# Shared and routed experts of an MoE layer put in one block of the program, with the first expert's tokens turned among the last shared products

## Chip, core and metric

One core of one Trainium2 chip runs one program that holds the whole layer. The metric is device microseconds of one execution. TensorE (PE) multiplies, ScalarE (ACT) and VectorE (DVE) split numbers and work on results, GpSimd (POOL) issues the indirect transfers, SyncE (SP) issues the plain ones.

## What is computed

`x` is 32 x 32 tokens of 512 values. The layer adds two attentions and then a mixture of experts:

```python
x = x + xattn(layernorm(x), ctx, ctx)
x = x + attn(layernorm(x), wq, wk, wv, wo)
h = layernorm(x)
shared_out = swiglu(h, shared_w1, shared_w2)             # FFN 1536, all 1024 tokens
w, idx = top_k(softmax(h @ wg.T), 8)                     # 64 experts, 8 for a token
buf = rows of h by expert, at most 160 for one expert
out_e = swiglu(buf[e], expert_w1[e], expert_w2[e])       # e = 0..63
x = x + shared_out + (the gated rows of out_e, added back at their tokens)
```

Everything is float32. A product is made of three: each operand is split into a high part (rounded to float32r) and a low part (the rest), and high by high, high by low and low by high are summed in PSUM.

## The kernel before

The program is a sequence of blocks (`nc.Block()`), each with a list of instructions for every engine. At the end of a block all engines meet before the next one begins. The first blocks are the two attentions. The change is at the seam between the last two.

**Shared block** (tiles `d_...`). The 12 chunks (`J`) of the shared FFN are gone through twice, for the first and the second 512 tokens, 24 steps `n` in all. PE does `up(n)` (24 matmuls of 512 columns) and, three steps later (`LAG`), `down(n)` (12 matmuls into PSUM banks 4 to 7). After the 24th `down`, PE turns the first expert's tokens: four transposes of `XG` (L1429) and one of `XO` (L1430, the tokens beyond 128), into banks 1 and 2; it increments `xe_psum`. `XG` and `XO` were gathered from DRAM by POOL long before. VectorE adds the shared result to `X` four rows of tiles at a time: `add_shared(0)` in the middle, `add_shared(1)` as its last work in the block (L1240, four instructions, waiting for `dn_done` 24). SP then stores these rows, `store_rows(1)` (L1002). Earlier SP has loaded the first eight units of expert weights into `ring` (L1030). ACT and DVE have already split the first two (`EARLY`) of them, into space of `XSh` and `XSl` (L1106, L1274).

**Routed block** (tiles `e_...`). The weights of an expert are nine units of 1 MB: three steps `b` of a gate, an upper and a down unit. `ring` and `e_more` hold ten units (`R`); from unit 10 on, SP reloads a slot when PE is done with it (L1509). ACT's `high` (L1521) copies a unit to its high part, DVE's `low` (L1601) makes the low part, PE multiplies. Split parts are kept in five places (`HELD`): the two in `XSh`/`XSl` and three in `e_WH`/`e_WL`. Each engine follows an order written out by hand. For the first step it is

```python
# PE
gates_of(0)      # 12 matmuls L1709-1711, waits for xel_done 1
if the expert has more than 128 tokens: over(0)   # 64 small matmuls L1740, PSUM bank 4
uppers_of(0)     # 12 matmuls L1709-1711
turn_tokens(1)   # 5 transposes L1696, L1699
gates_of(1)
# ACT: tokens_high(0), tokens_over(0), high(GATE, 1), high(UPPER, 1), silu(0), ...
# DVE: tokens_low(0), low(GATE, 1), low(UPPER, 1), product(0), ...
```

`tokens_high(0)` (L1554) and `tokens_low(0)` (L1623) split the turned tokens into `e_XEh` and `e_XEl`; `gates_of(0)` cannot begin before. `silu(0)` waits until both stores of shared rows have landed (`so_out` 32), since it writes over `X`. `weigh(e)` scales an expert's result into `X`, and POOL scatters it, adding, into the output. POOL keeps order with a tiny addition on a one-column tile `tick` (`hold`).

The SBUF space of the `d_` tiles is given back at the end of the shared block, and the `e_` tiles lie over it: `e_more`, `e_WH`, `e_WL` first, then `e_GTh`, `e_GTl`, `e_XEh`, `e_XEl`, `e_XEo`.

Of the kernel before, what the change touches and what calls it, by code (L numbers as in the profile page):

```python
# [7 lines left out]
F32R = mybir.dt.float32r  # L8
BF16 = mybir.dt.bfloat16
I32 = mybir.dt.int32  # L10
ALU = mybir.AluOpType
# [3 lines left out]
P = 128  # L15
# [4 lines left out]
G = D // P  # L20
# [99 lines left out]
def program(nc, x, ctx_k, ctx_v, ctx_l, wq, wk, wv, wo, bq, bk, bv, bo, wg, shared, experts, out):  # L120
    root = ExitStack()
    with root:
# [19 lines left out]
        narrow = sb("narrow", [1, NE], I32)  # L142
        unused = sb("unused", [P, 1])
        x_dram = x.rearrange("b s d -> (b s) d").rearrange("(t p) d -> p t d", p=P)
# [11 lines left out]
        with ExitStack() as st:  # L156
# [234 lines left out]
            @block.scalar  # L391
            def _(act):
                copy_tiles(act, ps, XT, small, ln_done, std_ready, xt_psum, xt_copied)

                def copy_turned(b):

                    act.wait_ge(t_done, b + 1)
                    if b >= 2:
                        act.wait_ge(pv_done, b - 1)
                    act.activation(PT[:, b % 2, :, :, :].rearrange("p k g n -> p (k g n)"),  # L400
                                   ps[:, 4:6, :].rearrange("p k n -> p (k n)"), ACT.Copy).then_inc(pt_ready, 1)

# [11 lines left out]
                act.activation(unused[:, :], ident[:, 0:1], ACT.Sqrt)  # L414

# [72 lines left out]
        with ExitStack() as st:  # L488
# [193 lines left out]
            def _(act):  # L682
# [35 lines left out]
                for t in range(TT + 2):  # L718
# [14 lines left out]
                act.activation(unused[:, :], ident[:, 0:1], ACT.Sqrt)  # L733

# [114 lines left out]
        gathered = [sem(f"gathered{i}") for i in range(2)]  # L849
        so_out = sem("so_out")  # L850
        routing = root.enter_context(ExitStack())
# [50 lines left out]
        with ExitStack() as st:  # L902
# [25 lines left out]
            kept = sb("d_kept", [P, 2, NE])  # L928
            tick = sb("d_tick", [P, 1])

# [50 lines left out]

            block = st.enter_context(nc.Block())

# [4 lines left out]
            def h_view(n, part):  # L988

                return ps[:, (2 * n + part) % H_BANKS, :]  # L990

            def gs(n, part):
# [4 lines left out]
            def _(sp):  # L997
                def store_rows(half):

                    tiles = slice(4 * half, 4 * half + 4)  # L1000
                    sp.wait_ge(so_added, 4 * half + 4)
                    sp.dma_start(out_tiles[:, tiles, :], X[:, tiles, :]).then_inc(so_out, 16)  # L1002

# [20 lines left out]
                for i in range(RING):  # L1024
# [5 lines left out]
                    sp.dma_start(ring[:, at * UNIT:(at + 1) * UNIT], source(i)).then_inc(unit_in[i % R], 16)  # L1030
                store_rows(1)
                sp.wait_ge(zero_out, 32)
# [76 lines left out]
            def _(dve):  # L1109
# [124 lines left out]

                def add_shared(half):

                    dve.wait_ge(dn_done, J * half + J)
                    for t in range(4):
                        row = 4 * half + t
                        dve.tensor_tensor(X[:, row, :], X[:, row, :], ps[:, 4 + t, :], ALU.add).then_inc(so_added, 1)  # L1240

                layernorm(dve, X, XN, mv, small, Tally(dve, ln_done), std_ready, xn_ready)
# [6 lines left out]
                for n in range(2 * J):  # L1249
                    if 1 < n + 1 < 2 * J:  # L1250
                        low_up(n + 1)
                    if n == J + LAG:
                        add_shared(0)
                    product(n)
                    low_down(n)
                    low(n)
                    if n == 1:
                        rank()
                    if n == 2:
                        weights_of_chosen()  # L1260
                    if 3 <= n < 6:
                        weight_part(n - 3)
                    if n == 4:
                        split_rank()
                    if 0 <= n - FIRST < NG:
                        onehot(n - FIRST)
                    if n == FIRST + 3:
                        lister.then(dve.scalar_tensor_tensor(slot[:, 1:2], quarter[:, 0:1], -32.0, slot[:, 1:2], ALU.mult, ALU.add))
                        read_lists(0, 4)
                read_lists(4, NE)  # L1270
                for i in range(EARLY):
                    h, l = early_halves(i)
                    dve.wait_ge(hi_done, i + 1)
                    dve.tensor_tensor(l, early_unit(i), h, ALU.subtract).then_inc(lo_done, 1)  # L1274
                add_shared(1)

            @block.gpsimd
            def _(pool):
# [15 lines left out]
                pool.iota(slot[:, :], [[P, 2]], base=T, channel_multiplier=1, **exact).then_inc(consts, 1)  # L1294
                pool.memset(tick[:, :], 0.0).then_inc(consts, 1)
                for k in range(G):
# [4 lines left out]
                pool.wait_ge(list_ready, 2)  # L1301
                pool.tensor_tensor(tick[:, :], tick[:, :], tick[:, :], ALU.add).then_inc(ticked, 1)
                pool.wait_ge(ticked, 1)
# [4 lines left out]
            def _(pe):  # L1308
# [89 lines left out]
                def list_slots(g):  # L1398
# [8 lines left out]
                    last.then_inc(lm_psum, 1)  # L1407

                pe.wait_ge(wg_in, 16)
                for half in range(2):  # L1410
# [4 lines left out]
                for n in range(2 * J + LAG):  # L1415
# [4 lines left out]
                    if 0 <= n - FIRST - 1 < NG:  # L1420
                        list_rows(n - FIRST - 1)
                    if n >= LAG:
                        down(n - LAG)
                    if 0 <= n - FIRST - 1 < NG:
                        list_slots(n - FIRST - 1)
                first_ps, first_over_ps = turned_tokens(0)
                pe.wait_ge(gathered[0], 32)
                for k in range(G):
                    pe.transpose(first_ps[:, k * P:(k + 1) * P], XG[:, 0, k * P:(k + 1) * P], ident[:, :])  # L1429
                pe.transpose(first_over_ps, XO[:, 0, :], ident[:, :]).then_inc(xe_psum, 1)  # L1430

# [3 lines left out]
        with ExitStack() as st:  # L1435
            sb = allocator(st)
            more = sb("e_more", [P, MORE * UNIT])
            WH = sb("e_WH", [P, HELD - EARLY, UNIT], F32R)
            WL = sb("e_WL", [P, HELD - EARLY, UNIT], F32R)
            GTh = sb("e_GTh", [P, 2, G, P], F32R)  # L1440
            GTl = sb("e_GTl", [P, 2, G, P], F32R)
            XEh = sb("e_XEh", [P, 2, G, P], F32R)
            XEl = sb("e_XEl", [P, 2, G, P], F32R)
            XEo = sb("e_XEo", [P, 2, G, CAP2])
# [3 lines left out]
            tick = sb("e_tick", [P, 1])  # L1448

# [35 lines left out]
            y2_ready = sem("e_y2_ready")  # L1485
            ticked = sem("e_ticked")
            added = sem("e_added")
# [7 lines left out]

            block = st.enter_context(nc.Block())

            @block.sync
            def _(sp):
                for i in range(RING, 3 * NP):  # L1500
                    if i >= R:
                        kind, n = ORDER[i - R]
# [9 lines left out]
            def _(act):  # L1512
# [10 lines left out]
                def silu(n):  # L1523
                    act.wait_ge(g_done, n + 1)
                    if n == 0:
                        act.wait_ge(so_out, 32)
                    if n >= 2:
# [35 lines left out]
                def weigh(e):  # L1563

                    act.wait_ge(d_done, NB * e + NB)
                    if e >= 1:
                        act.wait_ge(added, 32 * e)
                    act.activation(Y, down_ps, ACT.Copy, scale=gates[:, e, 0:1]).then_inc(y_ready, 1)
# [27 lines left out]
            def _(dve):  # L1596
# [34 lines left out]

                tokens_low(0)
                low(GATE, 1)
                for n in range(NP):
# [17 lines left out]
            def _(pool):  # L1652
                pool.memset(tick[:, :], 0.0).then_inc(ticked, 1)

                def hold(before):

                    pool.wait_ge(ticked, before)
                    pool.tensor_tensor(tick[:, :], tick[:, :], tick[:, :], ALU.add).then_inc(ticked, 1)  # L1658
                    pool.wait_ge(ticked, before + 1)

                def scatter(e, held):
# [5 lines left out]
                    else:  # L1667
                        pool.wait_ge(so_out, 32)
                    hold(held)
# [18 lines left out]
            def _(pe):  # L1688
# [104 lines left out]
                for e in range(NE):  # L1793
                    now = pe.value_load(narrow[0:1, e:e + 1], min_val=0, max_val=1)
                    for b in range(NB):
# [89 lines left out]
```

## Time and profile before

| | us |
|---|---|
| median of 3 runs | 2461.51 (2460.89 to 2461.97) |
| the profiled execution | 2457.15 |
| its span, first to last instruction | 2455.4 |
| PE busy in the span | 2398.7 (98%) |
| DVE, ACT, POOL busy | 1941.4, 1687.5, 597.8 |
| mean granted TensorE clock | 0.993 of 2.4 GHz |

All times in rows are us from the start of the span, of the profiled execution. A timeline row gives start, duration, engine, line, operation, output <- inputs, number of merged instructions, and in square brackets the idle time of the engine before it with what ended it. The duration of a 512-column matmul in such a row (0.39) is longer than the step from one matmul to the next, because they are pipelined; steps are to be read from the starts.

### The profile page before, as it was taken

The page shows a single profiled execution, that of the slowest core. Times are in us where ns is not written, and L with a number is a line of the kernel's source. Part 1 is how long each engine was busy: PE and PEld are TensorE (multiplying, and loading weights), DVE is VectorE, ACT ScalarE, POOL GpSimd, SP SyncE. Part 2 cuts the span into 40 slices and gives each one's busy share as a digit, 9 for nine tenths or more (in the row PEclk, how much of TensorE's full clock was granted, in tenths as well). Part 3 has the DMA queues.
Part 4 walks back from the last instruction along what each step waited for, and adds up shares of the span by engine and source line. Part 5 has one row for each costly group of instructions (what it writes and reads, how often), then busy time and mean ns, then how long its engine had stood idle before and what let it go on. Part 6 is the DMA issues. An engine that isn't in the chain of part 4 may idle for free.

```text
span 2455.4 us, 50749 instructions
## 1 busy us (share of the span) xinstructions
PE 2398.7 (98%) x20730; PEld 1950.8 (79%) x20730; DVE 1941.4 (79%) x1831; ACT 1687.5 (69%) x2121; POOL 597.8 (24%) x475
## 2 busy tenths in 40 slices
PE   7989899999999999999999999999999999999998
PEld 4667787778888888888888888888888888888886
DVE  6764676667999899989788989988778878866895
ACT  6743433356887788878677878877677767766784
POOL 1210200012322342223223322223222222212221
PEclk9999999999999999999999999999999999999999
DMA  7830232357999999999889989989888878878894
GB/s 269 287 143 2 108 116 89 139 213 303 374 390 354 348 375 389 380 325 376 306 322 348 372 328 380 381 325 357 292 316 322 322 291 325 323 279 293 327 349 137
DMA packets 126018, 716.84 MB, mean 292 GB/s; under 512 B 15584, under 2 KB 23904, under 8 KB 49920
## 3 DMA queue, kind: packets, MB, share of 16 engines
q1 hardware_dynamic: 100096, 670.09, 69.8%
q0 software_dynamic: 25600, 41.96, 8.4%
q8 instruction: 263, 4.31, 0.7%
q14 instruction: 59, 0.48, 0.1%
HBM read 686.49 MB, written 25.49 MB: 290 GB/s over the span
## 4 chain that ended last, share of the span: by engine, by line
PE 78%; issue 0%; POOL 0%; DVE 0%; ACT 0%; ACTq 0%; POOLq 0%; DVEq 0%
PE ps L1709 14%; PE ps L1711 14%; PE ps L1710 14%; PE ps L1787 7%; PE ps L1789 7%; PE ps L1788 7%; PE ps L1740 5%; PE ps L1759 4%; PE ps L1772 3%; PE ps L1696 1%; PE ps L1750 1%; PE ps L1699 0%; POOL out_rows L1672 0%; POOL out_rows L1670 0%; DVE e_XEl L1623 0%
## 5 line engine op out<-in xcount | busy, mean ns | idle before, releaser
L1601 DVE TENSOR_TENSOR e_WL<-ring,e_WH 128x2048 fp32r<-128x2048 f32 x231 | 528.9, 2290 | 118.4 <-ACT e_WH L1521 116.4
L1601 DVE TENSOR_TENSOR XSl<-ring,XSh 128x2048 fp32r<-128x2048 f32 x229 | 524.1, 2289 | 108.6 <-ACT XSh L1521 106.7
L1521 ACT ACTIVATE e_WH<-ring 128x2048 fp32r<-128x2048 f32 x231 | 442.4, 1916 | 54.9 <-PE ps L1711 28.2
L1521 ACT ACTIVATE XSh<-ring 128x2048 fp32r<-128x2048 f32 x229 | 438.7, 1916 | 54.0 <-PE ps L1711 28.6
L1658 POOL TENSOR_TENSOR e_tick<-e_tick 128x1 f32<-128x1 f32 x126 | 112.2, 890 | 1301.0 <-ACT X L1569 1183.7
L1709 PE MATMUL ps<-e_WH,e_XEh 128*128 128x512 f32 x920 | 362.0, 393 | 0.0
L1711 PE MATMUL ps<-e_WH,e_XEl 128*128 128x512 f32 x920 | 358.7, 390 | 0.0
L1710 PE MATMUL ps<-e_WL,e_XEh 128*128 128x512 f32 x920 | 358.2, 389 | 0.0
L1601 DVE TENSOR_TENSOR e_WL<-e_more,e_WH 128x2048 fp32r<-128x2048 f32 x114 | 260.9, 2289 | 53.1 <-ACT e_WH L1521 52.0
L1709 PE MATMUL ps<-XSh,e_XEh 128*128 128x512 f32 x616 | 243.0, 394 | 4.5 <-DVE e_XEl L1623 4.5
L1711 PE MATMUL ps<-XSh,e_XEl 128*128 128x512 f32 x616 | 240.9, 391 | 0.0
L1710 PE MATMUL ps<-XSl,e_XEh 128*128 128x512 f32 x616 | 240.6, 391 | 0.0
L1521 ACT ACTIVATE e_WH<-e_more 128x2048 fp32r<-128x2048 f32 x114 | 218.4, 1916 | 27.6 <-PE ps L1711 14.6
L1711 PEld LDWEIGHTS ps<-e_WH,e_XEl 128*128 128x128 f32 x920 | 172.7, 188 | 36.6
L1710 PEld LDWEIGHTS ps<-e_WL,e_XEh 128*128 128x128 f32 x920 | 172.9, 188 | 34.8
L1709 PEld LDWEIGHTS ps<-e_WH,e_XEh 128*128 128x128 f32 x920 | 172.8, 188 | 34.6
L1787 PE MATMUL ps<-e_WH,e_GTh 128*128 128x512 f32 x460 | 191.0, 415 | 0.0
L1789 PE MATMUL ps<-e_WH,e_GTl 128*128 128x512 f32 x460 | 180.9, 393 | 0.0
L1788 PE MATMUL ps<-e_WL,e_GTh 128*128 128x512 f32 x460 | 179.8, 391 | 0.0
L1672 POOL DMA_INDIRECT out_rows<-X,lists x64 | 174.6, 2729 | 19.5 <-issue 19.5
L1529 ACT ACTIVATE X<-ps 128x512 f32<-128x512 f32 x192 | 115.1, 600 | 63.3 <-PE ps L1711 63.3
L1709 PEld LDWEIGHTS ps<-XSh,e_XEh 128*128 128x128 f32 x616 | 116.1, 189 | 28.2 <-DVE e_XEl L1623 4.7
(247 smaller groups left out, 4486.6 us busy)
## 6 DMA issues: line engine op xcount, KB each, us to landing
ring<-in_experts SPq DMA_DIRECT2D x462, 1024.0 KB, 8.2
e_more<-in_experts SPq DMA_DIRECT2D x114, 1024.0 KB, 8.1
ring<-in_shared SPq DMA_DIRECT2D x12, 1536.0 KB, 6.8
a_K<-in_ctx_k SPq DMA_DIRECT2D x32, 514.0 KB, 4.9
a_V<-in_ctx_v SPq DMA_DIRECT2D x32, 512.0 KB, 6.0
X<-in_x SPq DMA_DIRECT2D x4, 512.0 KB, 5.0
a_VL<-in_ctx_l SPq DMA_DIRECT2D x32, 64.0 KB, 5.1
xn_scratch<-ring SPq DMA_DIRECT2D x1, 2048.0 KB, 8.3
```

Of the source, the lines that this page charges most:

```text
L1521: act.activation(halves(nth)[0], unit(i), ACT.Copy).then_inc(hi_done, 1)
L1529: act.activation(SL[n % 2], gate_ps, ACT.Silu).then_inc(silu_done, 1)
L1601: dve.tensor_tensor(l, unit(place(kind, n)), h, ALU.subtract).then_inc(lo_done, 1)
L1658: pool.tensor_tensor(tick[:, :], tick[:, :], tick[:, :], ALU.add).then_inc(ticked, 1)
L1672: pool.indirect_dma_start(out4, bass.IndirectOffsetOnAxis(lists[:, 1, e, 1:2], 0), Y2, None, compute_op=ALU.add).then_inc(added, 16)
L1709: pe.matmul(dst, h, wh, start=(k == 0), stop=False)
L1710: pe.matmul(dst, h, wl, start=False, stop=False)
L1711: last = pe.matmul(dst, l, wh, start=False, stop=(k == G - 1))
L1740: pe.matmul(over_ps[32 * c:32 * c + 32, kind * P:(kind + 1) * P], XEo[:, e % 2, k, :], w[:, k * D + c * P:k * D + (c + 1) * P], start=(kin ...
L1787: pe.matmul(down_ps, h, wh, start=(b == 0 and j == 0), stop=False)
L1788: pe.matmul(down_ps, h, wl, start=False, stop=False)
L1789: last = pe.matmul(down_ps, l, wh, start=False, stop=(b == NB - 1 and j == G - 1))
```

## The change

The shared and the routed part share one block, so that the engines do not meet between them. Waits take the place of the meeting: SP and ACT wait for `dn_done` 24 before they write into space that the shared part used (SP for `lo_done` 2 too), PE waits for `so_added` 8 before `over(0)`, which writes bank 4, and `weigh(0)` and the first scatter wait for the second store. `so_out` becomes two semaphores, one for each store; `silu(0)` waits for the first alone. The second store is issued by SP after the units 8 and 9. PE turns the first tokens before the last `down` instead of after it. `add_shared(1)` comes behind `tokens_low(0)` on DVE. `XEh`, `XEl` and `XEo` lie ahead of the other `e_` tiles, over `WS`, `RLO` and `RHI` (8 KB a partition) and the first KB of the `d_` tiles; `e_more`, `e_WH` and `e_WL` so lie 9 KB further on. The tile `tick` shares a two-column tile with `unused`.

```diff
-        unused = sb("unused", [P, 1])
+        columns = sb("columns", [P, 2])
+        unused, tick = columns[:, 0:1], columns[:, 1:2]
...
-            block = st.enter_context(nc.Block())      # shared part
+            block = root.enter_context(nc.Block())
...
+            def add_shared(dve, half):
+                dve.wait_ge(dn_done, J * half + J)
+                for t in range(4):
+                    row = 4 * half + t
+                    dve.tensor_tensor(X[:, row, :], X[:, row, :], ps[:, 4 + t, :], ALU.add).then_inc(so_added, 1)
...
-                store_rows(1)                         # SP, shared part
-                add_shared(1)                         # DVE, shared part
...
+                    if n == 2 * J + LAG - 1:          # PE, shared part
+                        first_tokens()
                     if n >= LAG:
                         down(n - LAG)
-                first_ps, first_over_ps = turned_tokens(0)
-                pe.wait_ge(gathered[0], 32)
-                for k in range(G):
-                    pe.transpose(first_ps[:, k * P:(k + 1) * P], XG[:, 0, k * P:(k + 1) * P], ident[:, :])
-                pe.transpose(first_over_ps, XO[:, 0, :], ident[:, :]).then_inc(xe_psum, 1)
...
+            XEh = sb("e_XEh", [P, 2, G, P], F32R)
+            XEl = sb("e_XEl", [P, 2, G, P], F32R)
+            XEo = sb("e_XEo", [P, 2, G, CAP2])
             more = sb("e_more", [P, MORE * UNIT])
...
-            block = st.enter_context(nc.Block())      # routed part
             @block.sync
             def _(sp):
+                sp.wait_ge(dn_done, 2 * J)
+                sp.wait_ge(lo_done, EARLY)
                 for i in range(RING, 3 * NP):
+                    if i == R:
+                        sp.wait_ge(so_added, 8)
+                        sp.dma_start(out_tiles[:, 4:8, :], X[:, 4:8, :]).then_inc(so_out[1], 16)
...
                     if n == 0:
-                        act.wait_ge(so_out, 32)       # silu(0)
+                        act.wait_ge(so_out[0], 16)
...
                 tokens_high(0)
                 tokens_over(0)
+                act.wait_ge(dn_done, 2 * J)
                 high(GATE, 1)
...
                 tokens_low(0)
+                add_shared(dve, 1)
                 low(GATE, 1)
...
-                pool.memset(tick[:, :], 0.0).then_inc(ticked, 1)
...
                         if n == 0:
+                            pe.wait_ge(so_added, 8)
                             with pe.If(now < 1):
                                 over(n)
```

`first_tokens()` holds the removed transposes, with a wait for `gf_done` 24 beside that for the gather (banks 1 and 2 are read by the last shared product of DVE).

## Rows read from the trace of the kernel before

**Rows 1.** The page, part 1: busy time, share of the span, instructions.

```profile
PE 2398.7 (98%) x20730; PEld 1950.8 (79%) x20730; DVE 1941.4 (79%) x1831; ACT 1687.5 (69%) x2121; POOL 597.8 (24%) x475
```

**Rows 2.** Busy time of each engine in stretches: clock, DMA share, GB/s last.

```profile
900.00:1100.00 200.00, 200.00 (x1162) 164.78 (x1161) 180.85 (x138) 163.13 (x180) 61.73 (x42) 1.00 0.98 370
...
1300.00:1500.00 200.00, 199.37 (x1239) 163.84 (x1238) 175.55 (x133) 160.09 (x176) 60.42 (x42) 1.00 0.95 357
```

**Rows 3.** Waits of PE, 535 to 2440: us in total, times, longest.

```profile
PE ps L1759 <- issue: 0.6, 1, 0.6
```

**Rows 4.** Timeline of PE across the seam.

```profile
516.24 0.39 PE L1342 MATMUL ps<-d_DNh,d_GS 128*128 128x512 f32 x1
516.47 0.60 PE L1429 MATMUL ps<-ident,XG 128*128 128x128 f32 x4
516.91 0.27 PE L1430 MATMUL ps<-ident,XO 128*128 128x128 f32 x1
521.67 0.47 PE L1709 MATMUL ps<-XSh,e_XEh 128*128 128x512 f32 x1 [4.49 <-DVE e_XEl L1623]
...
526.18 1.96 PE L1740 MATMUL ps<-ring,e_XEo 128*32 128x128 f32 x64
```

**Rows 5.** Timelines of ACT, DVE and SP across the seam.

```profile
507.68 3.70 ACT L1106 ACTIVATE XSh<-ring 128x2048 fp32r<-128x2048 f32 x2
520.05 0.60 ACT L1554 ACTIVATE e_XEh<-ps 128x512 fp32r<-128x512 f32 x1 [8.66 <-PEq L902]
...
520.70 3.71 ACT L1521 ACTIVATE e_WH<-ring 128x2048 fp32r<-128x2048 f32 x2
526.29 0.60 ACT L1529 ACTIVATE X<-ps 128x512 f32<-128x512 f32 x1 [1.88 <-PE ps L1711]
...
511.06 4.49 DVE L1274 TENSOR_TENSOR XSl<-ring,XSh 128x2048 fp32r<-128x2048 f32 x2
516.67 2.48 DVE L1240 TENSOR_TENSOR X<-X,ps 128x512 f32<-128x512 f32 x4 [1.12 <-PE ps L1342]
520.68 0.69 DVE L1623 TENSOR_TENSOR e_XEl<-ps,e_XEh 128x512 fp32r<-128x512 f32 x1 [1.52 <-ACT e_XEh L1554]
522.64 4.50 DVE L1601 TENSOR_TENSOR e_WL<-ring,e_WH 128x2048 fp32r<-128x2048 f32 x2 [1.27 <-ACT e_WH L1521]
...
519.18 0.40 SPq L1002 DMA_DIRECT2D out_rows<-X  x1
520.03 1.63 SPq L1509 DMA_DIRECT2D e_more<-in_experts  x2
```

**Rows 6.** Busy time of each engine in two stretches at the seam.

```profile
505.40:517.20 11.80, 11.78 (x55) 9.58 (x53) 9.39 (x15) 5.36 (x5) 0.00 (x0) 1.00 0.47 178
...
521.60:525.30 3.70, 3.63 (x9) 2.93 (x10) 2.66 (x2) 2.81 (x2) 1.23 (x2) 0.55 1.02 321
```

**Rows 7.** Timeline of PE: the second turn, then two whole products.

```profile
530.97 0.60 PE L1696 MATMUL ps<-ident,XG 128*128 128x128 f32 x4
...
531.43 0.48 PE L1709 MATMUL ps<-e_WH,e_XEh 128*128 128x512 f32 x1
531.75 0.39 PE L1710 MATMUL ps<-e_WL,e_XEh 128*128 128x512 f32 x1
...
537.08 1.95 PE L1740 MATMUL ps<-ring,e_XEo 128*32 128x128 f32 x64
```

**Rows 8.** Timeline of POOL: the first gather.

```profile
385.82 1.17 POOL L897 DMA_INDIRECT XG<-xn_scratch,lists  x1 [0.30 <-POOL d_tick L1302]
```

**Rows 9.** Waits of the weight loads of PE, 530 to the end.

```profile
PEld ps L1740 <- issue: 17.6, 50, 0.4
```

**Rows 10.** The page, part 5: matmuls by the place of the split weights.

```profile
L1709 PE MATMUL ps<-e_WH,e_XEh 128*128 128x512 f32 x920 | 362.0, 393 | 0.0
...
L1709 PE MATMUL ps<-XSh,e_XEh 128*128 128x512 f32 x616 | 243.0, 394 | 4.5 <-DVE e_XEl L1623 4.5
...
L1787 PE MATMUL ps<-e_WH,e_GTh 128*128 128x512 f32 x460 | 191.0, 415 | 0.0
```

More of the change, by code:

```diff
@@ L413, in _ @@
                 act.wait_ge(ident_ready, 1)
-                act.activation(unused[:, :], ident[:, 0:1], ACT.Sqrt)
+                act.activation(unused, ident[:, 0:1], ACT.Sqrt)
             @block.vector
@@ L732, in _ @@
                         act.activation(S[:, t % 2, :, :], S[:, t % 2, :, :], ACT.Exp, scale=SCALE).then_inc(exp_done, 1)
-                act.activation(unused[:, :], ident[:, 0:1], ACT.Sqrt)
+                act.activation(unused, ident[:, 0:1], ACT.Sqrt)
             @block.vector
@@ L849, in program @@
         gathered = [sem(f"gathered{i}") for i in range(2)]
-        so_out = sem("so_out")
+        so_out = [sem(f"so_out{i}") for i in range(2)]
         routing = root.enter_context(ExitStack())
@@ L928, in program @@
             kept = sb("d_kept", [P, 2, NE])
-            tick = sb("d_tick", [P, 1])
             XN = ring[:, PAIR:PAIR + TT * D].rearrange("p (t d) -> p t d", t=TT)
@@ L1001, in store_rows @@
                     sp.wait_ge(so_added, 4 * half + 4)
-                    sp.dma_start(out_tiles[:, tiles, :], X[:, tiles, :]).then_inc(so_out, 16)
+                    sp.dma_start(out_tiles[:, tiles, :], X[:, tiles, :]).then_inc(so_out[half], 16)
                 sp.dma_start(wgs, wg).then_inc(wg_in, 16)
@@ L1233, in read_lists @@
                     dve.tensor_copy(lists[:, 0, es, :].rearrange("p e w -> p w e"), tok).then_inc(list_ready, 1)
[L1235 to L1240, printed above, removed]
                 layernorm(dve, X, XN, mv, small, Tally(dve, ln_done), std_ready, xn_ready)
@@ L1252, in _ @@
                     if n == J + LAG:
-                        add_shared(0)
+                        add_shared(dve, 0)
                     product(n)
@@ L1294, in _ @@
                 pool.iota(slot[:, :], [[P, 2]], base=T, channel_multiplier=1, **exact).then_inc(consts, 1)
-                pool.memset(tick[:, :], 0.0).then_inc(consts, 1)
+                pool.memset(tick, 0.0).then_inc(consts, 1)
                 for k in range(G):
@@ L1301, in _ @@
                 pool.wait_ge(list_ready, 2)
-                pool.tensor_tensor(tick[:, :], tick[:, :], tick[:, :], ALU.add).then_inc(ticked, 1)
+                pool.tensor_tensor(tick, tick, tick, ALU.add).then_inc(ticked, 1)
                 pool.wait_ge(ticked, 1)
@@ L1407, in list_slots, with first_tokens @@
                     last.then_inc(lm_psum, 1)
+                def first_tokens():
+                    first_ps, first_over_ps = turned_tokens(0)
+                    pe.wait_ge(gathered[0], 32)
+                    pe.wait_ge(gf_done, 2 * J)
+                    for k in range(G):
+                        pe.transpose(first_ps[:, k * P:(k + 1) * P], XG[:, 0, k * P:(k + 1) * P], ident[:, :])
+                    pe.transpose(first_over_ps, XO[:, 0, :], ident[:, :]).then_inc(xe_psum, 1)
                 pe.wait_ge(wg_in, 16)
@@ L1441, in program @@
             GTl = sb("e_GTl", [P, 2, G, P], F32R)
-            XEh = sb("e_XEh", [P, 2, G, P], F32R)
-            XEl = sb("e_XEl", [P, 2, G, P], F32R)
-            XEo = sb("e_XEo", [P, 2, G, CAP2])
             SLo = sb("e_SLo", [P, P])
@@ L1447, in program @@
             GTo = sb("e_GTo", [P, 2, G, CAP2])
-            tick = sb("e_tick", [P, 1])
             SL = [X[:, i, :] for i in range(2)]
@@ L1485, in program @@
             y2_ready = sem("e_y2_ready")
-            ticked = sem("e_ticked")
             added = sem("e_added")
@@ L1567, in weigh @@
                         act.wait_ge(added, 32 * e)
+                    else:
+                        act.wait_ge(so_out[1], 16)
                     act.activation(Y, down_ps, ACT.Copy, scale=gates[:, e, 0:1]).then_inc(y_ready, 1)
@@ L1652, in _ @@
             def _(pool):
-                pool.memset(tick[:, :], 0.0).then_inc(ticked, 1)
                 def hold(before):
                     pool.wait_ge(ticked, before)
-                    pool.tensor_tensor(tick[:, :], tick[:, :], tick[:, :], ALU.add).then_inc(ticked, 1)
+                    pool.tensor_tensor(tick, tick, tick, ALU.add).then_inc(ticked, 1)
                     pool.wait_ge(ticked, before + 1)
@@ L1667, in scatter @@
                     else:
-                        pool.wait_ge(so_out, 32)
+                        pool.wait_ge(so_out[0], 16)
+                        pool.wait_ge(so_out[1], 16)
                     hold(held)
```

## The prediction

> **What bounds the kernel.** I read the busy times first, then stretches of the span, then the waits of PE, then the timeline at the seam. PE is busy for 98% of the span, DVE for 79%, ACT for 69% [rows 1]. That alone could hide a stretch where something else paces. So I look at stretches of the routed part: between 900 and 1100 us PE is busy 200.00 of 200 us, although DMA is at 0.98 there and DVE at 180.85 us; the worst stretch is 1300 to 1500, with 199.37 [rows 2]. From 535 to 2440 the list of PE's waits holds one of 0.6 us that no engine explains, and no wait of any size for a transfer [rows 3]. After the seam PE sets the time: what PE starts earlier, it ends earlier.
>
> At the seam it stops. The last shared matmul starts at 516.24, five transposes follow until 516.91 + 0.27 = 517.18, and the first routed matmul starts at 521.67, after 4.49 us of idleness [rows 4]. What fills them stands in the other engines' rows: DVE adds the shared result, 516.67 + 2.48 = 519.15; SP issues the store at 519.18; all engines meet, and ACT starts its first split at 520.05, DVE the low part at 520.68, ready at 521.37, and PE starts 0.30 later [rows 5]. There is a second loss behind it: from 521.6 to 525.3 the granted clock is 0.55, and 9 matmuls take 3.7 us, where before the idleness it was 1.00 [rows 6]. 0.55 is the lower level, 1.2 GHz, with a little of the upper one.
>
> **The change, step by step.** I count on PE from the start of the last shared matmul to the start of `over(0)` (L1740). Before, that is 526.18 - 516.24 = 9.94 us [rows 4].
>
> *The turn goes ahead of the last `down`.* It removes no instruction. A turn takes 531.43 - 530.97 = 0.46 us, and the first step of large matmuls after it is 531.75 - 531.43 = 0.32 instead of 0.23 [rows 4, 7]: 0.46 + 0.09 = 0.55. So the last shared matmul starts at 516.24 + 0.55 = 516.79. What the turn needs is there: the gather was issued at 385.82 [rows 8], and the last product of DVE lies before its work of 511.06 [rows 5]. `down(23)` begins 11 steps of 0.23 before its last matmul, at 513.7, so the tokens are turned at 514.2.
>
> *`tokens_high(0)` and `tokens_low(0)`.* ACT is free from 507.68 + 3.70 = 511.38, and does 0.60 us from about 514.6. DVE is busy with the early low parts until 511.06 + 4.49 = 515.55, then 0.69: 516.24, and with the 0.30 of a release PE may read at 516.54 [rows 5]. PE wants it at 516.79 + 0.23 = 517.02. The cover is 0.5 us; beyond it each us that DVE is late costs one.
>
> *`gates_of(0)` follows without a gap, at the full clock.* It starts at 517.02 instead of 521.67: 4.65 us. Two whole products in a row take 537.08 - 531.43 = 5.65, so one takes 2.83 [rows 7]; before, this one took 526.18 - 521.67 = 4.51 [rows 4]. The clock gives 4.51 - 2.83 = 1.68. It would be over at 519.85.
>
> *The new wait of PE for `so_added` 8.* It can cost up to its whole lateness. DVE started its additions 516.67 - 516.24 = 0.43 after the start of the last shared matmul [rows 4, 5]; now from 516.79 + 0.43 = 517.22 to 519.70, and with 0.30 PE may go on at 520.00. That is 0.15 after `gates_of(0)`. Behind the wait comes a branch; weight loads at such branches stood idle 17.6 / 50 = 0.35 us each [rows 9], which lies beside running matmuls as long as PE is not waiting. The wait costs 0 if the additions are a little earlier, and 0.15 + 0.35 = 0.5 if the branch comes on top. I take 0.2: `over(0)` at 520.05. Behind it on PE wait `uppers_of(0)` and all that follows, and for that DVE's `product(0)` and SP's first reload; all move with PE.
>
> Sum: 9.94 before; after, 0.23 + 2.83 + 0.2 for the part behind the last shared matmul, and 0.55 for the turn ahead of it, 3.81. The gain is **6.13 us**: 4.65 + 1.68 - 0.2.
>
> *What lies beside it.* ACT's wait for `dn_done` ends at about 517.2. It then makes `high(GATE, 1)` and `high(UPPER, 1)` in 3.71 [rows 5], until 521.0, and `silu(0)` until 521.6. DVE makes `low(GATE, 1)` after its additions, 519.70 to 522.0, and `low(UPPER, 1)` to 524.3 (4.50 for two [rows 5]). PE wants the first at `gates_of(1)`: `over(0)` 1.9, `uppers_of(0)` 2.83 and a turn 0.46 after 520.05, so at 525.3. Cover 3 us. Before it was ready at 522.64 + 2.25 = 524.9 for a use at 531.43, a larger one; that is the term I would look at if PE stops later. `silu(0)` waiting for one store instead of two gives nothing: it was released by the gate product at 526.29, not by the store [rows 5]. SP issues units 8 and 9 at about 517.3 instead of 520.03, since their space comes free with `dn_done`; the store at about 519.8 instead of 519.18 [rows 5]. Behind it on SP waits only the first reload, not due before `uppers_of(0)` ends at 524.8. The store is next needed by `weigh(0)`, tens of us later. POOL has one memset less, and its gather 6 us earlier. All these cost nothing; without cover the store would cost at most what a delayed reload costs, and the ring holds ten units when PE has used none.
>
> *The moved tiles.* The trace has the same product from two places of the split weights: 393 ns from `e_WH`, 394 from `XSh` [rows 10]. Between those places there is no difference to gain or lose; I take 0.
>
> *The code.* The Trainium skill, "Runtime: NRT & Kernel Launch", section "Instruction fetch mechanics", says that instructions are fetched in order in fixed blocks and that a taken branch out of the fetched ones must wait for a fetch. The change moves all of PE's later branches against such blocks. The only unexplained stop of PE in 1905 us is 0.6 us [rows 3], so I let the code move the time by 0.6 to either side, and by nothing in the middle. If the rule struck at `over(0)`, where PE no longer has slack ahead of its branch, the sum would be 5.5 instead of 6.1.
>
> The profiled execution would go from 2457.15 to 2451.0 us, its span from 2455.4 to 2449.3. The median of the runs is 4.36 above the profiled one; I leave that distance alone: 2461.51 - 6.13 = **2455.4 us**. 0.2%, about what a measurement of this kernel can tell from no change, is 4.9 us: faster is below 2456.6. The bounds: no wait (+0.2) and 0.6 from the code give a gain of 6.9, 2454.6; a wait of 0.5 and 0.6 lost give 5.2, 2456.3.
>
> **The rivals.**
>
> *A: the gap closes only in part, and the clock falls all the same.* If DVE is late at the seam, PE stops before `gates_of(0)` or before `over(0)`. The cover is 0.5 us at the first and none at the second. For it: DVE has 4.49 + 0.69 + 2.48 us of work in a row there [rows 5]. Against: 0.15 us late is not 4.49, and at the ordinary branches PE keeps its clock of 1.00 [rows 2]. A stop of 1 us with the 1.68 of the clock given back leaves 6.13 - 1 - 1.68 = 3.5 us: 2458.0.
>
> *B: no change.* The gain is given back downstream. In the stretches with DMA at 0.98 [rows 2] the transfers could be what paces, with PE's short waits hidden in its modelled ends. A start 6 us earlier would then only make PE wait longer. Against: reloads are themselves released by PE's products, so they move with it, and PE's waits name no transfer [rows 3]. 2461.5.
>
> *C: slower.* The moved tiles. `e_WH` and `e_WL` feed 920 x 3 + 460 x 3 = 4140 matmuls [rows 10]. If their new place made each step 1.5 ns longer, the gain would be gone (4140 x 1.5 ns = 6.2 us); from 2.7 ns on the kernel would be slower by over 0.2%. At 3 ns: 12.4 - 6.1 = 6.3 us more, 2467.8. For it, only that the place is new; against, the 1 ns between two places that far apart.
>
> **How the numbers follow.** Forecast 0.66, A 0.15, B 0.12, C 0.07. The forecast case has its own range of 2454.6 to 2456.3, and a small part of it, 0.03, may be measured above 2456.6 because medians of single runs scatter by half a us. Faster is then 0.63; C beyond 0.2% is 0.05; the rest, 0.32, is within 0.2%. For the range I add 1.2 us of scatter below, 2453.4, and go up through A and the lower edge of B, 2460.8. Outside are most of B, C and a tail below, 0.2 together.
>
> **What would show it.** Right: PE without a gap from `down(23)` through `gates_of(0)`, first routed matmul near 517.0, granted clock 1.00 in the stretch behind it, `over(0)` near 520.05, and the rest of the timeline 6.1 us earlier, line by line. Wrong in step one: an idle entry of PE ahead of L1709 released by `e_XEl`. Wrong in the wait: one ahead of L1740 released by the additions, over 0.5 us, or a clock below 1.00 after it. B would show as PE idleness after 530 where there was none, or a shift of L1740 that the last rows don't have. C would show in the mean of L1709 to L1711 from `e_WH`. A wrong figure altogether would come from a difference between the executions, such as another distance between the profiled one and the median.

## The result, and the profile after

The changed kernel took 2452.75 us (median of 7 runs, 2450.47 to 2457.05), the kernel before 2461.51 us (7 runs, 2456.62 to 2463.76). The ratio is 0.9974, 95% interval 0.9963 to 0.9984: 6.4 us less, with 3.9 to 9.1 in the interval. Faster by 0.26%, with 0.16 to 0.37% in the interval. Forecast were 2455.4 us and a gain of 6.13. By the ratio the new time is 2455.1; the median itself lies 0.65 us below the forecast range of 2453.4 to 2460.8. The profiled execution took 2450.86 us, its span was 2449.1.

The busy times of the page after, to be read beside [rows 1]. PE has 2.6 us less. 1.6 of them are the first routed product, which kept PE busy for 4.51 us before and for 2.88 after:

```profile
PE 2396.1 (98%) x20730; PEld 1948.4 (80%) x20730; DVE 1940.4 (79%) x1831; ACT 1687.1 (69%) x2121; POOL 596.9 (24%) x474
```

The timelines of PE, ACT, DVE and SP at the seam of the kernel after. They answer to [rows 4, 5]; the lines of the code have moved (L1340 is the shared product, L1413 and L1414 the turn, L1717 to L1719 the routed product, L1748 `over`, L997 the shared additions):

```profile
511.82 0.39 PE L1340 MATMUL ps<-d_DNh,d_GS 128*128 128x512 f32 x1
512.05 0.60 PE L1413 MATMUL ps<-ident,XG 128*128 128x128 f32 x4
512.49 0.27 PE L1414 MATMUL ps<-ident,XO 128*128 128x128 f32 x1
512.51 0.48 PE L1340 MATMUL ps<-d_DNh,d_GS 128*128 128x512 f32 x1
512.83 0.39 PE L1340 MATMUL ps<-d_DNl,d_GS 128*128 128x512 f32 x1
...
515.13 0.39 PE L1340 MATMUL ps<-d_DNh,d_GS 128*128 128x512 f32 x1
515.35 0.39 PE L1717 MATMUL ps<-XSh,e_XEh 128*128 128x512 f32 x1
...
517.85 0.39 PE L1719 MATMUL ps<-XSh,e_XEl 128*128 128x512 f32 x1
518.33 1.95 PE L1748 MATMUL ps<-ring,e_XEo 128*32 128x128 f32 x64
...
512.80 0.60 ACT L1559 ACTIVATE e_XEh<-ps 128x512 fp32r<-128x512 f32 x1 [3.11 <-PE ps L1414]
...
519.17 0.58 ACT L1534 ACTIVATE X<-ps 128x512 f32<-128x512 f32 x1
...
513.75 0.68 DVE L1631 TENSOR_TENSOR e_XEl<-ps,e_XEh 128x512 fp32r<-128x512 f32 x1
515.55 2.48 DVE L997 TENSOR_TENSOR X<-X,ps 128x512 f32<-128x512 f32 x4 [1.12 <-PE ps L1340]
517.95 4.49 DVE L1609 TENSOR_TENSOR e_WL<-ring,e_WH 128x2048 fp32r<-128x2048 f32 x2
...
515.55 0.81 SPq L1514 DMA_DIRECT2D e_more<-in_experts  x2
518.06 0.40 SPq L1505 DMA_DIRECT2D out_rows<-X  x1
```

PE goes from the shared products at 515.13 into the routed ones at 515.35, one step of 0.22 us, with no idle entry. The only thing left is ahead of `over(0)`: the last product matmul starts at 517.85 and L1748 at 518.33, 0.48 later. At the same place of the kernel before the distance to 526.18 is 0.32:

```profile
525.86 0.40 PE L1711 MATMUL ps<-XSh,e_XEl 128*128 128x512 f32 x1
```

DVE's additions end at 515.55 + 2.48 = 518.03, 0.30 ahead of 518.33, so it is their release that PE waits for.

The stretch from the first routed matmul to `over(0)` of the kernel after has the full clock, where [rows 6] show 0.55. The columns, as there: stretch and its length, busy us of PE, PEld, DVE, ACT and POOL with the number of instructions, granted clock, DMA share, GB/s.

```profile
515.35:518.30 2.95, 2.88 (x13) 2.06 (x11) 2.75 (x5) 2.75 (x2) 0.94 (x1) 1.00 0.81 222
```

**Where the 6.3 us of span come from.** I measure the seam on PE from the end of `down(22)` (start of the next instruction) to the start of `over(0)`. Before, `down(23)` begins 12 steps, 2.72 us, ahead of the turn at 516.47, so at 513.75: the seam is 526.18 - 513.75 = 12.43 us. After, it is 518.33 - 512.05 = 6.28. The seam gives **6.15 us**. The rest lies outside it: everything ahead of the seam was 513.75 - 512.05 = 1.70 shorter in this execution, the way from `over(0)` to the last matmul 1.21 longer (1918.27 and 1919.48, see below), and the last matmul to the end 0.34 longer. 6.15 + 1.70 - 1.21 - 0.34 = 6.30.

The longer way is in the list of PE's waits after, 535 to the end, to be read beside [rows 3]:

```profile
PE ps L1795 <- issue: 1.7, 2, 1.2
PE ps L1767 <- DVE e_GTl L1637: 0.3, 1, 0.3
```

The 1.7 us are two stops that nothing in the profile explains: one of 1.16 us between the four transposes of a product's result (L1767) and the `down` behind them, and one of 0.49 inside a `down`, behind its first three matmuls:

```profile
1120.56 0.60 PE L1767 MATMUL ps<-ident,X 128*128 128x128 f32 x4
1122.32 0.50 PE L1795 MATMUL ps<-e_WH,e_GTh 128*128 128x512 f32 x1 [1.16 <-issue]
...
1675.22 0.40 PE L1797 MATMUL ps<-e_WH,e_GTl 128*128 128x512 f32 x1
1676.11 0.50 PE L1795 MATMUL ps<-e_WH,e_GTh 128*128 128x512 f32 x1 [0.49 <-issue]
```

### The profile page after: what moved, and what is told of

The parts are those of the page before. It is cut to its first block, busy times and chain, and to the rows that moved or that the text cites. A ratio compares the mean times of both kernels' runs of the same rounds, so it can differ in the third digit from the quotient of the medians.

```text
span 2449.1 us, 50741 instructions
## 1 busy us (share of the span) xinstructions
PE 2396.1 (98%) x20730; PEld 1948.4 (80%) x20730; DVE 1940.4 (79%) x1831; ACT 1687.1 (69%) x2121; POOL 596.9 (24%) x474
## 4 chain that ended last, share of the span: by engine, by line
PE 86%; DVE 1%; ACT 0%; issue 0%; POOL 0%; ACTq 0%; DVEq 0%; POOLq 0%
PE ps L1717 14%; PE ps L1719 14%; PE ps L1718 14%; PE ps L1340 7%; PE ps L1795 7%; PE ps L1797 7%; PE ps L1796 7%; PE ps L1748 5%; PE ps L1767 4%; PE ps L1780 3%; PE ps L1704 1%; PE ps L1758 1%; PE ps L1707 0%; PE ps L1313 0%; PE ps L1390 0%
## 5 line engine op out<-in xcount | busy, mean ns | idle before, releaser
L1665 POOL TENSOR_TENSOR columns<-columns 128x1 f32<-128x1 f32 x126 | 112.5, 893 | 1424.0 <-ACT X L1576 1223.8
L1717 PE MATMUL ps<-e_WH,e_XEh 128*128 128x512 f32 x920 | 361.9, 393 | 0.0
L1719 PE MATMUL ps<-e_WH,e_XEl 128*128 128x512 f32 x920 | 358.6, 390 | 0.0
L1717 PE MATMUL ps<-XSh,e_XEh 128*128 128x512 f32 x616 | 242.3, 393 | 0.0
L1719 PE MATMUL ps<-XSh,e_XEl 128*128 128x512 f32 x616 | 240.1, 390 | 0.0
L1719 PEld LDWEIGHTS ps<-e_WH,e_XEl 128*128 128x128 f32 x920 | 172.7, 188 | 36.6
L1717 PEld LDWEIGHTS ps<-e_WH,e_XEh 128*128 128x128 f32 x920 | 172.7, 188 | 34.7
L1719 PEld LDWEIGHTS ps<-XSh,e_XEl 128*128 128x128 f32 x616 | 115.6, 188 | 24.5
```

Source lines behind the costliest of these rows:

```text
L1717: pe.matmul(dst, h, wh, start=(k == 0), stop=False)
L1719: last = pe.matmul(dst, l, wh, start=False, stop=(k == G - 1))
```

## The experiments

Twelve more runs were made, of ten kernels (tick_own and shift32_again are the same, and after_again is the kernel after). For each the seam and the way from `over(0)` to PE's last matmul, both from the trace of its profiled execution, and that way less the stops that the list of PE's waits names:

| kernel | seam | way | way less stops | time of the profiled run |
|---|---|---|---|---|
| before | 12.43 | 1918.27 | 1917.4 | 2457.15 |
| after | 6.28 | 1919.48 | 1917.5 | 2450.86 |
| turn_only | 12.85 | 1919.87 | 1917.3 | 2460.37 |
| late_turn | 7.80 | 1919.73 | 1917.4 | 2454.14 |
| add_first | 11.18 | 1919.51 | 1917.3 | 2458.73 |
| bank_wait | 6.11 | 1917.90 | 1916.7 | 2452.01 |
| both_stores | 6.28 | 1925.51 | 1918.7 | 2465.15 |
| more_turns | 10.21 | 1919.11 | 1917.3 | 2455.15 |
| place_only | 12.39 | 1920.09 | 1917.1 | 2458.69 |
| tick_own | 6.28 | 1920.21 | 1918.3 | 2452.32 |
| shift32_again | 6.28 | 1920.78 | 1918.2 | 2456.40 |
| shift64 | 6.29 | 1918.38 | 1915.4 | 2450.99 |
| shift96 | 6.28 | 1917.41 | 1914.7 | 2450.36 |
| after_again | 6.28 | 1919.80 | 1917.5 | 2455.31 |

(The stops of both_stores include one of 5.81 us, told below.) What lies ahead of the seam is the same work in all of them, and took from 512.05 to 520.58 us. So a single time says little here, and the verdicts rest on the seam, of one traced execution each: it is 12.43 and 12.39 us in the two kernels with the old seam, and 6.28 or 6.29 in all seven executions in which nothing at it differs from the kernel after.

**Which half of the change brings the gain.**

turn_only, the kernel before with the turn ahead of the last `down`:

```diff
+                    if n == 2 * J + LAG - 1:
+                        (wait for the gather and for gf_done 24, then the five transposes)
                     if n >= LAG:
                         down(n - LAG)
...
-                (the five transposes)
```

> The kernel before, two blocks kept, with only the turn put ahead of the last down. The seam is measured on PE from the end of down(22) (start of the next instruction) to the start of over(0): 12.43 us before, 6.28 after. My theory: the meeting of the engines waits for the shared additions, and these now start 0.55 us later, so the turn alone gives nothing and costs 0.55: seam 13.0 us, PE idle about 5 us and the clock again at about half behind it. Rival (the early turn is what brings the gain): seam near 6.3 to 8 us.

late_turn, the kernel after with the turn behind:

```diff
-                    if n == 2 * J + LAG - 1:
-                        first_tokens()
...
+                first_tokens()
```

> The kernel after, one block, with the turn behind the last down again. My theory: ACT and DVE split the turned tokens while PE waits, 1.7 us of idleness; if the clock stays at 1.00 the seam is 7.9 us, so merging alone gives 4.5 of the 6.15; if 1.7 us of idleness is enough for the clock to fall, 9.6 us. Rival (both halves of the change are needed): seam 10 us or more.

add_first, the kernel after with the old order on DVE:

```diff
-                tokens_low(0)
                 add_shared(dve, 1)
+                tokens_low(0)
```

> The kernel after, with the four shared additions of DVE ahead of tokens_low(0), as they were. My theory: PE waits for DVE, first routed matmul 3.6 us later than in after. Seam 9.7 us with the clock at 1.00, 11.3 us if it falls. Rival (the order on DVE does not matter, the meeting was all): seam 6.3 us.

PE at the seam of turn_only with the additions of DVE and the store of SP, then the stretch of its first routed product:

```profile
515.00 0.60 PE L1427 MATMUL ps<-ident,XG 128*128 128x128 f32 x4
...
518.07 0.39 PE L1342 MATMUL ps<-d_DNh,d_GS 128*128 128x512 f32 x1
523.50 0.77 PE L1711 MATMUL ps<-XSh,e_XEh 128*128 128x512 f32 x1 [5.04 <-DVE e_XEl L1625]
...
527.85 1.96 PE L1742 MATMUL ps<-ring,e_XEo 128*32 128x128 f32 x64
...
518.50 2.48 DVE L1240 TENSOR_TENSOR X<-X,ps 128x512 f32<-128x512 f32 x4 [1.69 <-PE ps L1342]
...
521.01 0.40 SPq L1002 DMA_DIRECT2D out_rows<-X  x1
```

```profile
523.50:527.80 4.30, 4.29 (x12) 3.21 (x12) 3.33 (x2) 2.73 (x2) 1.16 (x2) 0.65 1.02 324
```

The same two views of late_turn:

```profile
516.36 0.60 PE L1413 MATMUL ps<-ident,XG 128*128 128x128 f32 x4
...
518.48 0.50 PE L1716 MATMUL ps<-XSh,e_XEh 128*128 128x512 f32 x1 [1.41 <-DVE e_XEl L1630]
...
521.44 1.95 PE L1747 MATMUL ps<-ring,e_XEo 128*32 128x128 f32 x64
```

```profile
518.48:521.40 2.92, 2.92 (x12) 2.18 (x12) 2.92 (x5) 2.92 (x2) 1.05 (x2) 1.00 0.99 410
```

And of add_first, with DVE:

```profile
515.00 0.60 PE L1413 MATMUL ps<-ident,XG 128*128 128x128 f32 x4
...
521.64 0.50 PE L1717 MATMUL ps<-XSh,e_XEh 128*128 128x512 f32 x1 [3.17 <-DVE e_XEl L1631]
...
526.18 1.95 PE L1748 MATMUL ps<-ring,e_XEo 128*32 128x128 f32 x64
...
518.50 2.48 DVE L997 TENSOR_TENSOR X<-X,ps 128x512 f32<-128x512 f32 x4 [1.72 <-PE ps L1340]
520.90 0.68 DVE L1631 TENSOR_TENSOR e_XEl<-ps,e_XEh 128x512 fp32r<-128x512 f32 x1
```

```profile
521.60:525.30 3.70, 3.66 (x10) 2.87 (x11) 3.70 (x2) 0.61 (x1) 0.00 (x0) 0.57 0.96 272
```

The turn alone gave nothing and cost 0.42 us (expected seam 13.0, measured 12.85). What PE waited for came later: the additions start 0.43 behind the last shared matmul, as before, and that matmul is later by the turn; the store and the meeting follow them.

late_turn, the kernel after without the early turn, has a seam of 7.80 us (expected 7.9): 12.43 - 7.80 = 4.63 of the 6.15. That is more than the shorter stop alone, 4.49 - 1.41 = 3.08. PE still idled for 1.41 us, but the clock stayed at 1.00, so 1.55 came with it, most of the 1.68 of the clock. The early turn is worth the remaining 1.52.

In add_first DVE makes the low part of the tokens only behind the additions, at 520.90, although the turn was early. PE idled for 3.17 us, the granted clock fell to 0.57, near the lower level, and the seam was 11.18 (expected 11.3). So the order of `tokens_low(0)` and `add_shared(1)` on DVE decides over 4.90 us of the 6.15. Here and in turn_only the clock is lost with the stop; behind the 1.41 us of late_turn it was not. The rivals of all three runs fell: the early turn does not bring the gain, the late turn does not leave 10 us, and the order on DVE does matter. One block with neither the early turn nor the new order was not run.

**The new wait of PE.** bank_wait, the kernel after with

```diff
-                            pe.wait_ge(so_added, 8)     # ahead of over(0)
+                            pe.wait_ge(so_added, 5)
...
+                            if e == 0:
+                                pe.wait_ge(so_added, 8) # ahead of turn_tokens(1)
```

> The kernel after, where over(0) waits only for the first shared addition (its bank, so_added 5), and turn_tokens(1) for all (so_added 8). My theory: the wait ahead of over(0) cost 0.16 us in the trace of after; seam 6.12 instead of 6.28 us, and the time against before is that of after (ratio 0.997 to 0.998). Rival (the wait costs a branch as well, 0.5 us in all): seam 5.8 us.

PE at its seam, from the turn over the last routed product matmul to `over(0)`:

```profile
514.96 0.60 PE L1413 MATMUL ps<-ident,XG 128*128 128x128 f32 x4
...
520.75 0.39 PE L1719 MATMUL ps<-XSh,e_XEl 128*128 128x512 f32 x1
521.07 1.95 PE L1748 MATMUL ps<-ring,e_XEo 128*32 128x128 f32 x64
```

The step ahead of L1748 is 0.32 instead of 0.48, the seam 6.11 (expected 6.12): the wait had cost 0.17 us, and no branch on top, so the rival of 5.8 fell. The time was 2451.84 us (6 runs), ratio to before 0.9973 (0.9958 to 0.9987). The step is too small to tell this time from that of after.

**The stores.** both_stores is the kernel after with one more line in `silu(0)`:

```diff
                         act.wait_ge(so_out[0], 16)
+                        act.wait_ge(so_out[1], 16)
```

> The kernel after, where silu(0) waits for both stores again. The prediction held this wait to be worth nothing, since in the kernel before it was PE that released silu(0). My theory now: in the merged kernel it counts, because PE comes 6 us earlier and the store does not (issued 6.0 us after the end of down(22), 8.2 us to land): silu(0) at 14.2 us after the end of down(22), while gates_of(1) wants it at 11.5; PE stops 3.6 us ahead of gates_of(1) (0.8 to 6.3 with the shortest and longest landing of the store), and 1.7 us more if the clock falls. Rival (worth nothing): no stop there, the first 20 us of the routed part as in after.

Timelines of PE, ACT and SP, and the stretch behind:

```profile
531.61 0.60 PE L1705 MATMUL ps<-ident,XG 128*128 128x128 f32 x4
532.04 0.27 PE L1708 MATMUL ps<-ident,XO 128*128 128x128 f32 x1
538.12 0.80 PE L1718 MATMUL ps<-e_WH,e_XEh 128*128 128x512 f32 x1 [5.81 <-ACT X L1535]
...
537.47 0.60 ACT L1535 ACTIVATE X<-ps 128x512 f32<-128x512 f32 x1 [9.68 <-DMA out_rows<-X]
...
526.59 0.39 SPq L1505 DMA_DIRECT2D out_rows<-X  x1
```

```profile
537.00:545.00 8.00, 6.88 (x24) 5.51 (x24) 5.79 (x5) 7.44 (x9) 0.00 (x0) 0.74 0.51 206
```

The store was issued at 526.59 and let `silu(0)` go at 537.47, 10.9 us later. `gates_of(1)` waited 5.81 us for it (expected 3.6, with 0.8 to 6.3 for the shortest and longest landing), and the clock fell as well (0.74 in the mean of 8 us). The way from `over(0)` on is 1925.51 us, 5.7 to 6.0 longer than in after and after_again. Without the second semaphore the change would have given away at its third product almost all that it gained at the first. The rival, which was the prediction's own view, fell.

Two loads of weights were issued 2 us ahead of this store and two more 5 us behind it. In the kernel after the same store, not waited for, took 10.9 us too. The store of the kernel before at 519.18 went ahead of its two loads and landed after 5.4 us; but its first one, at 453.2, took 10.9. So the loads ahead are a likely cause of the longer landing, not a shown one.

**Does PE pace all that follows.** more_turns does the four transposes of `XG` ten times:

```diff
+                    for again in range(10):
                         for k in range(G):
                             pe.transpose(first_ps[:, k * P:(k + 1) * P], XG[:, 0, k * P:(k + 1) * P], ident[:, :])
```

> The kernel after, with the four transposes of XG done ten times instead of once, so 36 transposes of extra work for PE at the seam (0.11 us each, 4.0 us), everything behind them later. My theory (PE paces the whole routed part): seam 10.2 us, and from the start of over(0) to the last matmul 1917.3 us plus the stops of PE that no engine explains, as in before (1918.3, 0.6) and after (1919.5, 1.7). Rival (transfers pace part of it, so that a later start is partly caught up): that stretch 1 to 4 us shorter.

The seam is 10.21 (expected 10.2), 3.93 longer, and the way behind is 1917.3 less stops, as in after with 1917.5. Nothing of the 3.93 us was caught up. So no transfer paces the routed part at this start or up to 3.93 us later, although DMA's share is at 0.98 in places [rows 2], and rival B of the prediction fell.

**Does the place of the tiles cost.** place_only moves three lines of the kernel before:

```diff
+            XEh = sb("e_XEh", [P, 2, G, P], F32R)
+            XEl = sb("e_XEl", [P, 2, G, P], F32R)
+            XEo = sb("e_XEo", [P, 2, G, CAP2])
             more = sb("e_more", [P, MORE * UNIT])
...
-            (the same three)
```

> The kernel before, with e_XEh, e_XEl and e_XEo ahead of the other tiles of the routed part, as in after; nothing else. My theory: place is free: seam 12.4 us, over(0) to the last matmul 1917.3 us plus unexplained stops, product matmuls from e_WH 393 ns. Rival (place costs): a mean of 395 ns or more, or 4 us more in that stretch.

The runs with shifted tiles have these in place of or beside the tile of two columns:

```diff
-        columns = sb("columns", [P, 2])
-        unused, tick = columns[:, 0:1], columns[:, 1:2]
+        unused = sb("unused", [P, 1])[:, :]      # tick_own, shift32_again: 32 bytes further
+        tick = sb("tick", [P, 1])[:, :]
...
+        gap = sb("gap", [P, 16])                 # shift64, beside columns; [P, 24] in shift96
```

> The kernel after, with tick and unused as two tiles of one column each instead of one tile of two, so that all tiles behind them may lie a little further on. My theory: nothing changes, seam 6.28 us, time against before as in after, 0.997 to 0.998. Rival (the address of the large tiles counts): split operations of ACT or DVE off their 1916 and 2290 ns, or transfers slower, and a ratio above 0.999.

> The same kernel as tick_own, in which all tiles from the weights of the attention on (ring, XSh, e_WH and so on) lie 32 bytes further on than in after. Theory (the address counts a little): PE from over(0) to its last matmul, less its unexplained stops, again 1918.6 us where the other kernels have 1917.0 to 1917.8, product matmuls from e_WH 394 ns. Rival (chance of one execution): 1917.4 +- 0.4 us and 393 ns.

> The kernel after with an unused tile of 64 bytes a partition behind columns, so that the later tiles lie 64 bytes further on. Theory (only the place within 64 bytes counts): over(0) to the last matmul less stops 1917.4 us, 393 ns. Rival (any shift counts, or a period of 128 bytes): 1918.6 us, 394 ns.

> The kernel after with an unused tile of 96 bytes a partition, later tiles 96 bytes further on. Theory (the place within 64 bytes counts): as at 32 bytes, 1918.6 us less stops, 394 ns. Rival (chance): 1917.4 us, 393 ns.

The 9 KB (8 of the high and low tokens and 1 of `e_XEo`) by which `e_more`, `e_WH` and `e_WL` move cost nothing: place_only has the seam of before and 1917.1 us of way, and its rival fell. At 32 bytes tick_own gave 0.9976 of before, so its rival of 0.999 and more fell too. The shifts of 64 and 96 bytes gave something that neither theory said, a shorter way. The groups of PE's matmuls from 600 to 2400 us, in after_again and then in shift96 (where the lines stand one further down), busy time and mean ns behind the bar:

```profile
L1717 PE MATMUL ps<-e_WH,e_XEh 128*128 128x512 f32 x872 | 342.9, 393 | 0.0
...
L1797 PE MATMUL ps<-e_WH,e_GTl 128*128 128x512 f32 x432 | 169.9, 393 | 0.0
L1796 PE MATMUL ps<-e_WL,e_GTh 128*128 128x512 f32 x432 | 168.9, 391 | 0.0
```

```profile
L1718 PE MATMUL ps<-e_WH,e_XEh 128*128 128x512 f32 x872 | 342.9, 393 | 0.0
...
L1798 PE MATMUL ps<-e_WH,e_GTl 128*128 128x512 f32 x435 | 170.7, 392 | 0.0
L1797 PE MATMUL ps<-e_WL,e_GTh 128*128 128x512 f32 x436 | 169.7, 389 | 0.0
```

The gate and upper products take the same, the `down` products 1 to 2 ns less a matmul, in both shift64 and shift96. The starts say it more sharply, since a row's duration is not its step. Take the mean step inside the products over the whole way, from the timelines of each execution. Behind a `down` matmul that reads `e_GTh` it is 230.4 to 230.7 ns in twelve of the 14, 229.3 in shift64 and 228.9 in shift96; behind a gate or upper matmul that reads `e_XEh` it is 227.1 to 227.3 in all. The way is 2.1 and 2.8 us shorter than in after_again. So the address counts by a ns or two, and 64 is not the period. At 32 bytes the way is 0.7 and 0.8 us longer (expected 1918.6, measured 1918.3 and 1918.2), but the unshifted kernels themselves lie between 1916.7 and 1917.5: that it is a cost of the address is not shown.

No single time shows any of this: 2450.99 and 2450.36 us lie at the lower edge of what the changed kernel itself did (2450.66 to 2457.27 in the runs of after_again). tick_own, timed more often, has 0.9976 of before with 0.9967 to 0.9985 in the interval, median 2454.04 of 12. Whether 64 or 96 bytes make a kernel that is reliably faster is open; each was timed once.

**The changed kernel again.** after_again is the kernel after, unchanged.

> The changed kernel itself once more, unchanged, for the spread between executions and for a ratio beside the others: 0.997 to 0.998 of before, seam 6.28 us again; the 513.75 and 512.05 us at which down(22) ended in before and after were chance, so here anything from 512 to 515.

Seam 6.28, median 2452.97 us of 10 runs, ratio 0.9969 (0.9959 to 0.9978) to a before of 2461.84 (15 runs). `down(22)` ended at 516.29, outside the expected 512 to 515: the part ahead of the seam varies by more than I thought.

What did not vary is the largest unexplained stop. It stands again at the same place, 604 us behind `over(0)`, and is again 1.16 us. place_only, in which PE does what it does in before, has it there too, and before has none. The rows of after_again and place_only:

```profile
1126.50 0.50 PE L1795 MATMUL ps<-e_WH,e_GTh 128*128 128x512 f32 x1 [1.16 <-issue]
```

```profile
1130.47 0.47 PE L1787 MATMUL ps<-e_WH,e_GTh 128*128 128x512 f32 x1 [1.36 <-issue]
```

Ten of the fourteen traces have it, with 1.16 to 1.59 us; before, bank_wait, more_turns and both_stores do not. It is 1.16 in both traces of the kernel after and 1.43 in tick_own and in shift32_again, which are one kernel. So it belongs to a kernel more than to chance, and the change is not needed for it.

## Why the prediction was right, step by step

*What bounds.* Right: the 3.93 us added at the seam came out at the end of PE's work in full.

*The turn ahead of the last `down`.* Right. Forecast 0.55 us; the trace has 0.46 + 0.09 again, and the last shared matmul 3.08 us after the end of `down(22)`, where the forecast says 0.55 + 2.49. It is not the source of the gain (turn_only), but the last 1.52 us of it need it (late_turn).

*The split tokens in time.* Right, and the closest call. `e_XEl` was ready at 513.75 + 0.68 = 514.43 for a use at 515.35, a cover of 0.9 less the 0.30 of a release, 0.6 with 0.5 forecast. add_first shows the price of losing it.

*First routed product without a gap and at the full clock.* Right: 4.65 + 1.68 forecast. From the end of `down(22)` to this product it is 7.92 us before and 3.30 after, 4.62 less; and the product with the wait behind it took 4.51 and 2.98, 1.53 less, or 1.70 without the 0.17 of the wait. late_turn adds a thing that the sum left out: the two are not one. A stop of 1.41 us lets the clock be.

*The wait for the additions.* Forecast 0.2 with 0 to 0.5; bank_wait measures 0.17. The branch did not come on top.

*Sum.* 6.13 forecast, 6.15 measured in the seam. The medians differ by more, 8.8 and 8.9 us in the two sets of runs, the ratios say 6.4 and 7.6; 6.15 is within both intervals. Whether something beyond the seam adds 1 us or so is open: the traces show none, and behind the seam those of after and after_again are 1.2 and 1.5 us longer than that of before.

*What cost nothing.* Two were right (SP's order, the moved tiles). One was wrong: that `silu(0)` waiting for one store instead of two "gives nothing". It was read from a kernel in which PE came late. The prediction's own times spoke against it: they have the store issued at about 519.8 and `silu(0)` beginning at 521.0, and none of the traced stores landed in 1.2 us; that of before took 5.4. In the kernel after the one semaphore is worth a stop of 5.8 us and some of the clock. The forecast number was not hurt, since the change has the right semaphore, but the reason was.

*The code.* The size of this term, 0.6 us to either side, was the one stop of [rows 3], and it was too small: the unexplained stops of PE were 0.6 us before and 1.7 in after, and in the other runs between 0.7 and 2.7. Their cause is open. The Trainium skill, "Runtime: NRT & Kernel Launch", section "Instruction fetch mechanics", has a taken branch out of the fetched instructions wait for a fetch. The traces neither confirm nor refute that as the cause: the stops at L1767 lie right behind a branch, the one of 1.16 us four transposes further, and the one of 0.49 inside a product with no branch ahead of it. place_only has the same instructions of PE in the same order as before, and 2.7 us of stops where before has 0.6. No run sets fetches apart from another cause.

*The rivals.* A, a partial gap and a fallen clock, is what add_first made. It did not occur here, and its price joined two things that need not come together: it took a stop of 1 us to cost the clock as well, and the 1.41 us of late_turn did not. B fell with more_turns. C did not occur; it was right that an address can count and wrong in what: not the move of the change, and a part of the matmuls only.

*The range.* It held the time by the ratio; the median of 7 lies 0.65 below it. "Medians of single runs scatter by half a us" was read from three runs; ten of the same kernel lay between 2450.66 and 2457.27.

## What to carry to other kernels

Where two blocks meet, look for the engine that paces both, and count its stop together with the clock behind it: here 4.65 and 1.68 us. To close such a seam take the barrier away, move its work early enough, and put the instruction that the pacing engine waits for first on the other engines; here the early turn alone gave nothing, and one block without the early turn or without the new order gave 4.63 and 1.25 of the 6.15 us. Then look again at every wait that was free because the pacing engine came late: the store that had cost nothing would have cost 5.8 us. A time at which a wait ends in the trace before holds only as long as the waiting engine is the late one.

## What the runs showed of the hardware

- A stop of 1.41 us left the granted clock of PE at 1.00 (late_turn); after 3.17 us it was 0.57 over 3.7 us (add_first), after 4.49 us 0.55 over 3.7 us [rows 6].
- A store of 1 MB issued 2 us behind two loads of 1 MB was waited for 10.9 us (both_stores); one issued ahead of two loads landed after 5.4 (before). That the loads are the cause is not shown.
- The step of the same 512-column matmuls is 1.3 and 1.7 ns shorter when later tiles of SBUF lie 64 and 96 bytes further on, behind the `down` matmuls that read `e_GTh`, and the same in gate and upper products. The cause was not found.
- PE stopped for 1.16 us at the same place in both traces of one kernel, and for 1.43 in both of another, with nothing in the profile to explain it.
- The same work ahead of the seam took from 512.05 to 520.58 us in 14 executions, while the way behind it was the same within 0.8 us once the stops were taken off, in the nine with no shift of 32 to 96 bytes and no wait for both stores: 1916.7 to 1917.5.
